# A fourth group of layer 1 split into high and low parts, in a cross-network kernel on one core

**Trace summary.** The page is one execution under the profiler, slowest core; times in us unless marked ns, Lnnn a source line. Parts: engine busy times, 40 slices in busy tenths (PEclk is TensorE's granted clock), DMA queues, the critical chain, the costliest instruction groups (busy, mean ns, idle before and its releaser), DMA issues.

```text
span 536.7 us, 5134 instructions
## 1 busy us (share of the span) xinstructions
PE 486.4 (91%) x1664; PEld 306.3 (57%) x1664; DVE 438.4 (82%) x409; ACT 259.4 (48%) x319; POOL 401.9 (75%) x241
## 2 busy tenths in 40 slices
PE   0039799999999999999999999999999999999996
PEld 0015356666566667566666667566666666566563
DVE  0348698989999897989898897989898897987970
ACT  1122636464564546445556436555555546555432
POOL 5775449898989797897989697888989573738450
PEclk9998999999999899999999899999999899999999
DMA  7599966676649585757666655857668553440000
GB/s 277 145 334 337 293 201 236 160 272 162 233 145 263 203 244 178 216 229 203 246 159 239 190 185 186 234 200 224 226 153 294 155 179 148 156 158 0 1 1 0
DMA packets 33965, 102.86 MB, mean 192 GB/s; under 512 B 6257, under 2 KB 18801, under 8 KB 23570
## 3 DMA queue, kind: packets, MB, share of 16 engines
q1 hardware_dynamic: 29842, 101.47, 58.4%
q0 software_dynamic: 4096, 1.06, 1.7%
HBM read 97.26 MB, written 5.24 MB: 191 GB/s over the span
## 4 chain that ended last, share of the span: by engine, by line
PE 65%; POOL 3%; DVE 2%; ACT 2%; issue 2%; DVEq 0%; ACTq 0%
PE y L536 29%; PE y L548 10%; PE y L529 10%; PE y L530 10%; POOL zl L347 2%; DVE z L452 2%; PE top L578 1%; PE top L564 1%; PE top L563 1%; ACT zh L370 1%; PE top L571 1%; POOL xg L340 1%; PE y L554 0%; PE top L583 0%; ACT h L393 0%
## 5 line engine op out<-in xcount | busy, mean ns | idle before, releaser
L347 POOL TENSOR_TENSOR zl<-z,zh 128x1024 fp32r<-128x1024 f32 x108 | 259.2, 2403 | 89.6 <-ACT zh L370 88.4
L536 PE MATMUL y<-z,w_whole 128*128 128x512 f32 x512 | 246.4, 610 | 33.1 <-DVE z L452 32.3
L452 DVE TENSOR_TENSOR z<-xb,h 128x1024 f32<-128x1024 f32 x211 | 249.2, 1214 | 6.5 <-ACT h L393 5.0
L370 ACT ACTIVATE zh<-z 128x1024 fp32r<-128x1024 f32 x115 | 121.7, 1058 | 137.3 <-DVE z L452 128.5
L536 PEld LDWEIGHTS y<-z,w_whole 128*128 128x128 f32 x512 | 99.8, 197 | 116.5 <-issue 104.7
L340 POOL DMA_INDIRECT xg<-in_table,idx x128 | 142.1, 1110 | 26.5 <-issue 24.5
L529 PE MATMUL y<-zh,w_hi 128*128 128x512 f32 x320 | 135.7, 424 | 9.1 <-ACT zh L370 6.1
L548 PE MATMUL y<-zl,w_hi 128*128 128x512 f32 x320 | 130.1, 496 | 2.7 <-POOL zl L347 2.7
L530 PE MATMUL y<-zh,w_lo 128*128 128x512 f32 x320 | 127.6, 399 | 0.0
L548 PEld LDWEIGHTS y<-zl,w_hi 128*128 128x128 f32 x320 | 60.5, 190 | 49.0 <-issue 37.3
L466 DVE TENSOR_TENSOR zl<-z_psum,zh 128x1024 fp32r<-128x1024 f32 x45 | 55.1, 1224 | 36.0 <-ACT zh L370 35.8
(11 more groups left out here) (29 smaller groups left out, 116.7 us busy)
## 6 DMA issues: line engine op xcount, KB each, us to landing
xb<-xx SPq DMA_DIRECT2D x64, 1024.0 KB, 5.2
xs<-xx SPq DMA_DIRECT2D x64, 256.0 KB, 6.4
xy<-xx SPq DMA_DIRECT2D x16, 512.0 KB, 4.4
xx<-xg SPq DMA_DIRECT2D x32, 128.0 KB
xg<-in_table,idx POOLq DMA_INDIRECT x128, 5.0
z<-in_w_split SPq DMA_DIRECT2D x1, 1280.0 KB, 7.4
wt<-in_wt SPq DMA_DIRECT2D x2, 512.0 KB
xx<-xg SPq DMA_DIRECT2D x32, 32.0 KB
```

Of the source, the lines that this page charges most:

```text
L347: pool.tensor_tensor(zl_of(layer, t, g), z_of(layer, t, g), zh_of(layer, t, g).bitcast(F32), ALU.subtract).then_inc(s_zl_pool, 1)
L370: act.activation(zh_of(layer, t, g), z_of(layer, t, g), ACT.Copy).then_inc(s_zh, 1)
L452: dve.tensor_tensor(z_of(layer, t, g), many, one.unsqueeze(1).broadcast_to([P, GC, N]), ALU.mult).then_inc(s_z, 1)
L536: step = pe.matmul(acc, w_whole[:, n, j, :], zs[:, j, :], start=opens and j == 0, stop=ends and j == GC - 1)
```

**Timings so far.**

| what | value |
| --- | --- |
| time, median of 3 (lowest to highest) | 538.94 us (537.67 to 539.24) |
| the profiled execution's own time | 538.49 us |
| its span in the profile | 536.7 us |
| PE, DVE, ACT, POOL busy | 486.4, 438.4, 259.4, 401.9 us |
| granted TensorE clock, mean | 0.981 |

**Computes.**

```python
h = x                                            # (512, 32, 16)
for i in range(3):                               # 128 outputs each
    z = (x0[:, :, None, :] * h[:, None, :, :]).reshape(B, F * G, E)
    y = relu(einsum('oc,bce->boe', Ws[i], z) + bs[i][None, :, None])
    x_keep, h = (y[:, :64], y[:, 64:]) if i != 2 else (y, y)
    xs.append(x_keep)
z = sum(concatenate(xs, axis=1), axis=2)         # (512, 256)
h = concatenate([z, dense_ctx], axis=1)
h = maximum(h @ W_top1 + b_top1, 0)
h = maximum(h @ W_top2 + b_top2, 0)
out = h @ W_top3
```

**Patch.** Group 4 of layer 1 is no longer whole but split, so that a round has five whole groups in layers 1 and 2, against six before, and eleven split groups against ten; layer 0 has its two whole groups as before. The z of that group lies in the PSUM buffer, and VectorE makes its zl. Which groups the weight arrays w_hi, w_lo and w_whole hold follows from `is_split`.

```diff
-WHOLE_AT = (1, 4, 7)
+WHOLES_OF = {1: (1, 7), 2: (1, 4, 7)}
...
-BY_DVE = {(2, 0), (2, 3), (2, 6)}
+BY_DVE = {(2, 0), (1, 4), (2, 3), (2, 6)}
...
 def is_split(layer, g):
-    return layer > 0 and g not in WHOLE_AT
+    return layer > 0 and g not in WHOLES_OF[layer]
```

**Outcome.** New time over old: 1.0086, so slower.

The changed kernel takes 540.99 us (median of 20 runs, 538.26 to 544.61); the kernel before, measured again beside it, 537.63 us (20 runs, 531.81 to 542.91). The ratio is 1.0086, with a 95% interval of 1.0060 to 1.0112: the change costs 3.2 to 6.0 us. The profiled execution of the changed kernel took 544.61 us with a span of 542.8 us, the profiled one of before 538.49 us; the first is the longest of its kernel's 20 runs, the second a little above the median of its kernel. (The "fourth group" of the title is group number 4, the sixth of layer 1's eight groups to be split.)

A forecast was written before the change was run, and what follows sets the result against it. VectorE's round of about 29.68 us was taken to overtake TensorE's, turning its 5.4 us saving into waits; 0.27 us over some 13 rounds is 3.5 us, partly covered, so 2 us lost: 541.0 us, range 534.5 to 546.0.

The forecast's parts named there:

- TensorE saves 0.34 us a round: TensorE's chain: one group a round goes from 1.72 us whole to about 1.38 us split, some 5.4 us over 16 tiles.
- VectorE's round of 29.68 us: VectorE's round: 28.55 us before, plus one new subtraction of 1.13 us, becomes about 29.68 us.
- 0.27 us over 13 rounds, cut to 2 us: VectorE's new round exceeds TensorE's earlier round by 0.27 us, 3.5 us over some 13 full rounds; 2 us taken.
- The other side: VectorE's 1.83 us wait and lead absorb the subtraction, TensorE stays the limit: about 534.5 us; over 0.3% faster, chance 0.28.

**Why the prediction was right.**

It said 541.0 us, and the median is 540.99 us; that the two agree to the hundredth is luck, since the kernel before came out at 537.63 us over 20 runs and not at 538.94 us. It forecast a loss of 2.1 us; the loss by the ratio is 4.6 us (3.2 to 6.0). The mechanism was right, that VectorE's round overtakes TensorE's; the size of the loss was not.

**The main cause.** VectorE gets one subtraction more a round, and its round grows from 28.7 to 29.57 us. In the early rounds that is longer than the round of the kernel before (28.9 us on average), and longer than the 28.1 to 28.7 us for which TensorE was busy in the first three of them after the change. So TensorE's saving turns into waits for a rounded z, and these rounds become longer. The kernel before with nothing added but one VectorE operation of this size took 542.36 us, 1.21% more than before (0.64 to 1.78%; 4 to 5 us against runs at the same granted clock), and its round was 29.50 us. The changed kernel with the subtraction left out took 534.79 us, level with before (ratio 1.0001, 0.9963 to 1.0039), with a round of 28.76 us.

**TensorE saves 0.34 us a round: not seen in the time of the change, and only in part without the new limit.** The prediction took 1.72 us for a whole group and 1.38 us for a split one, 5.4 us over 16 tiles. With the subtraction left out, so that VectorE has no more work than before, nothing of it shows in the time (534.79 us, ratio 1.0001): a loop through GpSimd holds the plain rounds at 28.7 us. That loop is GpSimd's gathers and subtractions, then layer 0's products on VectorE, held up behind the last subtraction, then GpSimd's first subtraction again. With ScalarE's relu of layer 0 one place later in the round, which takes the 1.83 us wait out of VectorE's round, the kernel with the split took 533.49 us and the one without it 535.13 us. So 1.6 us of the 5.4 came through by the medians.

**VectorE's round of 29.68 us: right to 0.1 us, the reading behind it partly wrong.** The prediction added 1.13 us to a round of 28.55 us that it took for VectorE's own. In the early rounds it was 28.7 us, and a loop through GpSimd set it: with VectorE's wait of 1.83 us taken out of the kernel before, the round stayed at 28.73 us, and layer 0's products, which then met GpSimd's subtraction, took 4.56 us a pair instead of 2.35. In the changed kernel with the same move the last full round, in which GpSimd has no gathers left, took 27.74 us. In the kernel before as it stands, layer 0's products already met that subtraction, for some 0.36 us (2.71 us a pair). In the changed kernel VectorE comes later and misses it (GpSimd's subtraction ended at 274.13 us, the pair began at 274.81), and the pair takes 2.35 us. So the round grew by 0.87 us and not by 1.13.

The Trainium skill, "SBUF — State Buffer", section "Who interferes with whom", states that a VectorE instruction with two SBUF inputs contends with a GpSimd instruction that reads SBUF, and that whichever comes second waits. The trace agrees: GpSimd's subtraction ran from 146.89 to 149.29 us at its usual 2.40 us, and VectorE's pair from 146.95 to 151.51 us.

**The step that was mis-sized: 0.27 us over 13 rounds, cut to 2 us.** The prediction compared VectorE's new round with TensorE's average round, 29.41 us, products of the dense tower included. The rounds are not alike. In the early ones TensorE hardly set the pace: of rounds 3 to 6 three took 28.7 us, with TensorE busy for 28.0 of them; the mean of the four was 28.9 us, and they became 29.57 us each, 2.7 us lost in four rounds. In the eight later ones the mean before was 29.84 us, with the tower's products and, in two of them, a granted clock of 0.94; that is longer than VectorE's 29.57 us, and nothing was lost (238.82 us against 238.75). Ahead of round 3 the trace after is 5.0 us later, which the prediction did not have at all. 0.9 us of that is VectorE's operation again, in the last round before round 3: it grew from 24.68 to 25.59 us, and to 25.53 us with that operation alone. 3.7 us lie between the first two marks, where VectorE waited 4.19 us instead of 1.85 for a load of layer 0's input. All four kernels with eleven split groups take 19.8 to 21.9 us there, the three with ten 17.1 to 18.2 us, whether VectorE subtracts or not; why is open.

**The other side: VectorE's wait of 1.83 us as slack.** The prediction named, as the strongest way to a faster kernel, that this wait would absorb the subtraction. It did not: it stood at 1.83 us after the change, since ScalarE does layer 0's relu ahead of the rounding that VectorE waits for, and both follow VectorE's own products. With the relu moved one place later in the changed kernel it was gone, and the time was 533.49 us, 0.5% under the kernel before (0.1 to 0.8%); the same move in the kernel before was worth nothing that can be measured (535.13 us, ratio 0.9989, 0.9941 to 1.0037). That the loss goes with VectorE's wait is one more sign of where the pace was set.

**What to carry to other kernels.**

Before moving work off a busy engine, write down the round of each engine, waits that follow its own work included, and compare round by round: here TensorE, VectorE and GpSimd lay between 27.8 and 28.7 us in a plain round, and one more operation was enough for VectorE (1.13 us) or GpSimd (2.4 us) to set the pace. Busy shares don't show this: GpSimd at 75% had no room for one more subtraction (556.97 us with it), and VectorE at 82% none for its own. Ask of a wait what ends it: VectorE's 1.83 us hung on its own earlier work, by way of ScalarE, and so were part of its round and no slack.

**What the runs showed of the hardware.**

A VectorE product with two SBUF inputs, 2.35 us a pair alone, took 2.7 to 4.6 us where it met a subtraction of GpSimd, which kept its 2.4 us. In the kernel before, taking out the wait of 1.83 us thus brought the pair into a collision that cost as much: it grew from 2.71 to 4.56 us.

The spread of the runs goes with TensorE's granted clock: of the 19 runs of the kernel before beside the two runs with the relu later and the one with GpSimd subtracting, nine with a mean granted clock of 0.990 or more have a median of 533.4 us, ten with 0.984 or less one of 538.6 us, as far apart as the effect under study. Single traces of two kernels can therefore differ by several microseconds for this reason alone.
